# Two transformer layers on eight cores: a changed load order, WKV without a running maximum, one mean per ternary weight, and new engine orders

### What is the reference?

```python
def weight_quant(w):                       # stage b, for w_gate, w_up and w_down
    s = 1.0 / jnp.clip(jnp.mean(jnp.abs(w)), EPS, None)
    return jnp.clip(jnp.round(w * s), -1.0, 1.0) / s

def step(carry, kv_t):                     # stage c, over the 64 places of a sequence
    p, q, o = carry
    kt, vt = kv_t
    no = jnp.maximum(o, u + kt)
    A, E = jnp.exp(o - no), jnp.exp(u + kt - no)
    y = (A * p + E * vt) / (A * q + E)
    no2 = jnp.maximum(w + o, kt)
    A2, E2 = jnp.exp(w + o - no2), jnp.exp(kt - no2)
    return ((A2 * p + E2 * vt, A2 * q + E2, no2), y)

x = x + attention(layernorm(x), ctx)       # a
x = x + ternary_ffn(layernorm(x))          # b: rms_norm(silu(x Wg) * (x Wu)) Wd
x = x + wkv(w, u, layernorm(x), ctx)       # c
x = x + qdot(gelu(qdot(x, wg[0])) * qdot(x, wg[1]), w_linear)   # d, operands in e4m3
```

### What does the change do?

- Loads: the first half of the gating weight becomes the first of the large loads, ahead of w_gate; the second half follows the tail.
- WKV: the running maximum goes. The key less a growth (place times the positive part of w) goes through exp once into the scan, with the factor exp of w's negative part; the term of the present place has an exp of its own, held between two bounds.
- Ternary weights: each weight has its own row sum, matmul and mean, and is rounded once its own is there.
- Steps change engines: the variance of each layer norm and the scale of the up projection go from GpSimd to VectorE; the product of values and entering weights goes from GpSimd to VectorE too.
- The constants of the three fp8 weights have buffers of their own, and no longer share one that an earlier stage uses.
- The order of steps is new on all four engines; the steps of the third fp8 weight leave stages c and d.

```diff
+            sp.dma_start(raw8[:, 0, :], w_gating[:, 0:HC * D]).then_inc(E["ld_g8"], 16)
             sp.dma_start(raw[:, 0, :], w_gate).then_inc(E["ld_g"], 16)
             sp.dma_start(raw[:, 1, :], w_up).then_inc(E["ld_u"], 16)
             sp.dma_start(raw[:, 2, :], w_down).then_inc(E["ld_d"], 16)
-            sp.dma_start(raw8[:, 0:2, :].rearrange("p a n -> p (a n)"), w_gating).then_inc(E["ld_g8"], 16)
             sp.dma_start(tail[:], w_tail).then_inc(E["ld_tail"], 16)
+            sp.dma_start(raw8[:, 1, :], w_gating[:, HC * D:2 * HC * D]).then_inc(E["ld_u8"], 16)
...
-        magic = (magic_02, d_p.rearrange("p t c n -> p (t c n)"), magic_02)
+        magic = (q3[:].rearrange("p t s a d -> p (t s a d)"), w_const[:, 0, :], w_const[:, 1, :])
...
@@ TensorE: one sum for each weight
-            def w_add_rows():
+            def w_add_rows(w):
                 pe.wait_ge(E["p_set"], 5)
-                mm(bank[SUM_BANK][:, 0:3], ones[:], asum[:], start=True, stop=True)._wait_ge(E["w_abs"], 3).then_inc(E["w_sum"], 1)
+                if w:
+                    pe.wait_ge(E["w_scale"], 2 * w - 1)
+                mm(bank[SUM_BANK][:, w:w + 1], ones[:], asum[:, w:w + 1], start=True, stop=True)._wait_ge(E["w_abs"], w + 1).then_inc(E["w_sum"], 1)
...
@@ ScalarE, WKV
+            def c_enter(t):
+                act.wait_ge(E["c_k"], t + 1)
+                A.activation(c_in[:, t, 0, :, 1:SEG], c_k[:, t, :, :], ACT.Exp)._wait_ge(E["p_set"], 5).then_inc(E["c_b"], 1)
-                A.activation(c_ae[:, t, :, :, 1:SEG], c_d[:, t, :, :, :], ACT.Exp)._wait_ge(E["c_dr"], t + 1).then_inc(E["c_ae"], 1)
...
@@ VectorE, WKV: the steps that go
-            def c_exponents(t):
-                V.tensor_tensor_scan(c_o[:, t, :, :].rearrange(flat), decay[:].rearrange(flat), c_k[:, t, :, :].rearrange(flat),
-                                     NO_STATE, ALU.add, ALU.max)._wait_ge(E["c_kr"], t + 1).then_inc(E["c_or"], 1)
-            def c_carry_exponent(t):
-                    last = V.scalar_tensor_tensor(out=c_d[:, t, 0, s, :], in0=c_o[:, t, s, 0:S], scalar=wcol[:, c:c + 1],
-                                                  in1=c_o[:, t, s, 1:SEG], op0=ALU.add, op1=ALU.subtract)
-            def c_now_exponent(t):
-                V.tensor_tensor(c_D[:, t, :, :], c_D[:, t, :, :], c_o[:, t, :, 0:S], ALU.subtract)._wait_ge(E["c_ku"], t + 1).then_inc(E["c_D"], 1)
-            def c_past_and_now(t):
-                V.tensor_scalar(c_rm[:, t, 0, :, :], c_D[:, t, :, :], 0.0, -1.0, ALU.max, ALU.mult)._wait_ge(E["c_D"], t + 1)
-                V.tensor_scalar(c_rm[:, t, 1, :, :], c_D[:, t, :, :], 0.0, None, ALU.min).then_inc(E["c_rm"], 1)
-            def c_weights(t):
-                V.tensor_tensor(c_t1[:, t, 1, :, :], c_pq[:, t, 1, :, 0:S], c_AE[:, t, 0, :, :], ALU.mult)._wait_ge(E["c_Q"], t + 1).then_inc(E["c_t1"], 1)
@@ and the steps that come
+            def c_key(t):
+                V.tensor_tensor(c_k[:, t, :, :].rearrange("p (c b) n -> p c b n", b=PER),
+                                bank[3 + t][:, 0:D].rearrange("p (c b n) -> p c b n", c=DC, b=PER),
+                                grow[:].unsqueeze(2).broadcast_to([P, DC, PER, S]), ALU.subtract)._wait_ge(E["p_grow"], 1).then_inc(E["c_k"], 1)
+            def c_values_in(t):
+                V.tensor_tensor(c_in[:, t, 1, :, 1:SEG].rearrange("p (c b) n -> p c b n", b=PER),
+                                c_in[:, t, 0, :, 1:SEG].rearrange("p (c b) n -> p c b n", b=PER),
+                                ctxT[:, :, t, :].rearrange("p c (b n) -> p c b n", b=PER), ALU.mult)._wait_ge(E["c_b"], t + 1).then_inc(E["c_bv"], 1)
+            def c_bound_now(t):
+                V.tensor_scalar(c_e[:, t, :, :], c_now[:, t, :, :], NOW_LEAST, NOW_MOST, ALU.max, ALU.min)._wait_ge(E["c_now"], t + 1).then_inc(E["c_e"], 1)
+            def c_all_values(t):
+                dve.wait_ge(E["c_p"], t + 1)
+                V.tensor_tensor(c_num[:, t, :, :], c_pq[:, t, 0, :, 0:S], c_ev[:, t, :, :], ALU.add)._wait_ge(E["c_ev"], t + 1).then_inc(E["c_num"], 1)
...
@@ order of ScalarE
             w_add_columns(1, "ld_u")
-            w_add_columns(2, "ld_d")
             a_exp(0, 0)
             a_exp(0, 1)
+            w_add_columns(2, "ld_d")
             a_exp(0, 2)
             a_exp(0, 3)
...
@@ order of TensorE
             b_turn_hidden(1, 0)
-            c_turn(0)
             b_turn_hidden(1, 1)
             b_down(1)
+            c_turn(0)
             c_turn(1)
...
@@ order of VectorE
             a_take_queries_turned(1)
+            w_powers(0)
             a_maxima(0, 0)
...
             a_low(1, 2)
+            w_powers(2)
+            w_mean(2)
             a_low(1, 3)
             a_sum(0)
+            w_constants(2)
...
-            w_powers(2)
-            c_exponents(0)
-            w_constants(2)
-            c_carry_exponent(0)
...
@@ order of GpSimd, from the first weight on
+            w_put_on(0, 0)
+            w_take_off(0, 0)
+            rates()
...
-            w_put_on(2, 1)
-            w_put_on(2, 2)
-            variance(1, "d")
             root(1, "d")
-            w_put_on(2, 3)
-            w_take_off(2, 0)
-            w_take_off(2, 1)
-            w_take_off(2, 2)
-            w_take_off(2, 3)
```

More of the change, by code:

```diff
@@ L33 @@
 HUGE = 3.0e38
-NO_STATE = -1.0e38
+NOW_LEAST, NOW_MOST = math.exp(-80.0), math.exp(60.0)
 SEG = S + 1
@@ L125, in build @@
         wcol = tail[:, T_W:T_U]
-        ucol = tail[:, T_U:T_ALL]
+        ucol = tail[:, T_U:T_N]
+        ramp = tail[:, T_N:T_ALL]
         wgT = tern[:, 0, :].rearrange("p (i h) -> p i h", i=DC)
@@ L169, in build @@
         NS = DC * PER
-        decay = sb("decay", [P, NS, SEG])
+        keep = sb("keep", [P, NS, SEG])
+        grow = sb("grow", [P, DC, S])
+        wless = sb("wless", [P, DC])
+        wmore = sb("wmore", [P, DC])
+        wkeep = sb("wkeep", [P, DC])
+        unow = sb("unow", [P, DC])
         c_x = b_c
-        c_k = sb("c_k", [P, TILES, NS, SEG])
-        late = sb("late", [P, 2 * TILES * NS * SEG + TILES * NS * SEG + 10 * TILES * NS * S])
+        c_k = sb("c_k", [P, TILES, NS, S])
+        c_in = sb("c_in", [P, TILES, 2, NS, SEG])
+        late = sb("late", [P, TILES * (2 * NS * SEG + 5 * NS * S)])
         used = [0]
@@ L178, in late_part @@
             return late[:, used[0] - size:used[0]]
[L180 to L183, removed]
         c_pq = late_part(TILES * 2 * NS * SEG).rearrange("p (t a s n) -> p t a s n", t=TILES, a=2, s=NS)
[L185 to L190, removed]
+        c_now = late_part(TILES * NS * S).rearrange("p (t s n) -> p t s n", t=TILES, s=NS)
+        c_e = late_part(TILES * NS * S).rearrange("p (t s n) -> p t s n", t=TILES, s=NS)
+        c_ev = late_part(TILES * NS * S).rearrange("p (t s n) -> p t s n", t=TILES, s=NS)
+        c_den = late_part(TILES * NS * S).rearrange("p (t s n) -> p t s n", t=TILES, s=NS)
+        c_num = late_part(TILES * NS * S).rearrange("p (t s n) -> p t s n", t=TILES, s=NS)
+        c_rd = c_now
         c_y = sb("c_y", [P, TILES, DC, P])
@@ L273, in _ @@
             G.memset(ones[:], 1.0)
[L274 to L277, removed]
+            G.memset(c_in[:, :, :, :, 0], 0.0)
+            G.memset(keep[:, :, 0], 0.0)
+            G.memset(keep[:, :, 1:SEG], 1.0).then_inc(E["p_set"], 1)
             for b in range(PER):
@@ L295, in a_bias, with rates, keeps @@
                 G.tensor_tensor(x_all[:, t, :], x_all[:, t, :], bo, ALU.add)._wait_ge(E["ld_tail"], 16).then_inc(E["a_xb"], 1)
-            def decays():
-                pool.wait_ge(E["ld_tail"], 16)
+            def rates():
+                G.tensor_scalar(wless[:], wcol, 0.0, None, ALU.min)._wait_ge(E["ld_tail"], 16)
+                G.tensor_scalar(wmore[:], wcol, 0.0, None, ALU.max).then_inc(E["p_w"], 1)
+                G.tensor_tensor(unow[:], ucol, wmore[:], ALU.add)._wait_ge(E["p_w"], 1).then_inc(E["p_w"], 1)
                 for c in range(DC):
-                    last = G.tensor_scalar(decay[:, c * PER:(c + 1) * PER, 1:SEG], decay[:, c * PER:(c + 1) * PER, 1:SEG],
-                                           0.0, wcol[:, c:c + 1], ALU.mult, ALU.add)
+                    last = G.tensor_scalar(grow[:, c, :], ramp, wmore[:, c:c + 1], None, ALU.mult)
+                last.then_inc(E["p_grow"], 1)
+            def keeps():
+                pool.wait_ge(E["p_set"], 5)
+                for c in range(DC):
+                    last = G.tensor_scalar(keep[:, c * PER:(c + 1) * PER, 1:SEG], keep[:, c * PER:(c + 1) * PER, 1:SEG],
+                                           wkeep[:, c:c + 1], None, ALU.mult)
                     if c == 0:
-                        last._wait_ge(E["p_set"], 5)
-                last.then_inc(E["p_decay"], 1)
+                        last._wait_ge(E["p_wk"], 1)
+                last.then_inc(E["p_keep"], 1)
             def w_put_on(w, h):
@@ L370, in _ @@
+            w_take_off(0, 0)
+            rates()
+            w_put_on(0, 1)
             a_bias(0)
-            decays()
```

(182 more changed lines are left out.)

157 lines of the change are left out of this document (59 added, 98 removed).

### Where does the old version spend its time?

How to read it: one execution, slowest core, us unless ns; L and a number is a source line. 1 busy time by engine, 2 the same in 40 slices (tenths; PEclk the granted TensorE clock), 3 DMA queues, 4 the chain that set the end, 5 groups by cost and what they waited for, 6 DMA issues and landing times.

```text
span 102.9 us, 1558 instructions; the slowest of 8 cores (101.2 to 102.9 us)
## 1 busy us (share of the span) xinstructions
PE 71.1 (69%) x482; PEld 38.8 (38%) x486; DVE 78.8 (77%) x156; ACT 53.9 (52%) x96; POOL 57.9 (56%) x87
## 2 busy tenths in 40 slices
PE   3945789992698897660698944990299458679960
PEld 1333534431276644220234512520234136558530
DVE  0305668911999999915899769999999996899971
ACT  0896995419897979369863421463033143324010
POOL 6404000000067999996899699373973696996000
PEclk9999985555555559999556996559655965555799
DMA  1999999999993000000000000000000000000003
GB/s 36 155 249 262 312 319 370 296 271 350 311 336 145 0 0 0 0 0 0 3 0 0 6 0 0 0 0 0 0 0 0 0 0 0 0 3 0 6 0 102
DMA packets 2602, 9.08 MB, mean 88 GB/s; under 512 B 417, under 2 KB 1314, under 8 KB 1954
## 3 DMA queue, kind: packets, MB, share of 16 engines
q1 hardware_dynamic: 2160, 8.78, 28.3%
q10 hardware_dynamic: 434, 0.20, 0.7%
HBM read 8.72 MB, written 0.26 MB: 87 GB/s over the span
## 4 chain that ended last, share of the span: by engine, by line
DVE 33%; DMA 17%; POOL 15%; ACT 12%; issue 9%; PE 7%; SPq 3%; DVEq 0%; POOLq 0%; ACTq 0%
DMA raw<-in_w_down 17%; POOL raw L309 5%; POOL w L314 4%; PE bank L611 3%; ACT raw L827 3%; DVE late L1162 3%; DVE soft L1187 3%; DVE late L1131 2%; DVE soft L1183 2%; DVE late L1124 2%; DVE q L1062 2%; DVE soft L1029 2%; ACT w L820 2%; DVE a_x L980 2%; PE bank L442 2%
## 5 line engine op out<-in xcount | busy, mean ns | idle before, releaser
L442 PE MATMUL bank<-zeros 128*128 128x512 bf16 x66 | 24.1, 516 | 2.5 <-POOL eps L269 1.8
L442 PEld LDWEIGHTS bank<-zeros 128*128 128x128 bf16 x70 | 8.7, 128 | 12.9 <-issue 10.3
L295 POOL TENSOR_TENSOR x_all<-x_all,tail 128x256 f32<-128x256 f32 x2 | 2.3, 1151 | 19.7 <-DMA tail<-in_w_tail 19.7
L309 POOL TENSOR_TENSOR raw<-raw,q 128x512 f32<-128x512 f32 x8 | 11.2, 1412 | 0.6 <-DVE q L1066 0.6
L314 POOL TENSOR_TENSOR w<-raw,q 128x512 bf16<-128x512 f32 x8 | 9.9, 1256 | 0.0
L1029 DVE TENSOR_TENSOR soft<-soft 128x512 f16<-128x512 f32 x8 | 6.4, 820 | 4.3 <-ACT soft L809 4.2
L820 ACT ACTIVATE w<-raw 128x2048 bf16<-128x2048 f32 x3 | 5.7, 1909 | 5.0 <-DMA raw<-in_w_down 3.6
L674 PE MATMUL bank<-d_xT,w 128*128 128x128 fp8e4 x64 | 7.4, 311 | 1.4 <-ACT d_xT L878 1.4
L674 PEld LDWEIGHTS bank<-d_xT,w 128*128 128x128 bf16 x64 | 6.8, 146 | 2.2 <-issue 2.1
L827 ACT ACTIVATE raw<-raw,winv 128x1024 f32<-128x1024 f32 x6 | 6.7, 1144 | 0.4 <-DVE winv L1049 0.4
L611 PE MATMUL bank<-tern,b_qT 128*128 128x512 bf16 x16 | 5.5, 502 | 1.4 <-ACT b_qT L834 1.4
(11 more groups left out here) (161 smaller groups left out, 181.7 us busy)
## 6 DMA issues: line engine op xcount, KB each, us to landing
raw<-in_w_gating SPq DMA_DIRECT2D x1, 2048.0 KB, 22.0
raw<-in_w_gate SPq DMA_DIRECT2D x1, 1024.0 KB, 9.9
raw<-in_w_up SPq DMA_DIRECT2D x1, 1024.0 KB, 12.7
raw<-in_w_down SPq DMA_DIRECT2D x1, 1024.0 KB, 17.7
raw<-in_w_linear SPq DMA_DIRECT2D x1, 1024.0 KB, 25.4
lnw<-in_ln_w SPq DMA_DIRECT2D x1, 512.0 KB, 26.0
tail<-in_w_tail SPq DMA_DIRECT2D x1, 386.0 KB, 23.1
cb<-in_consts_b SPq DMA_DIRECT2D x1, 384.0 KB, 6.9
```

The costliest lines, as they stand in the source:

```text
L309: G.tensor_tensor(raw8[:, w, part], raw8[:, w, part], magic[w][:, part], ALU.add)._wait_ge(E["w_mag"], w + 1).then_inc(E["w_add"], 1)
L442: mm(bank[at][:], zeros[:, 0:P], zeros[:], start=True, stop=True)
```

### What were the times without the change?

| what | value |
|---|---|
| median of 3 runs | 104.37 us (103.86 to 104.75) |
| profiled execution | 104.51 us, span of its slowest core 102.9 us |
| spans of the 8 cores | 101.2 to 102.9 us, granted TensorE clock 0.718 to 0.797 |
| VectorE busy | 78.8 us (77%) |
| TensorE busy | 71.1 us (69%) |
| GpSimd busy | 57.9 us (56%) |
| ScalarE busy | 53.9 us (52%) |
| share of the chain that ended last | VectorE 33%, DMA 17%, GpSimd 15%, ScalarE 12%, TensorE 7% |
| landing after its issue, w_gate, w_up, w_down | 9.9, 12.7, 17.7 us |

### Faster or slower?

The kernel now needs 6.8% less time.

The changed kernel takes 97.50 us (97.02 to 97.98) against 104.56 us before on the same chip: ratio 0.9325, 95% interval 0.9239 to 0.9411. Measured again it took 97.66 us, ratio 0.9336 (0.925 to 0.9422). The forecast was 98.1 us.

What follows compares the result with a forecast made beforehand. VectorE, nearly without a gap from 64 to 86 us, was taken to set the span there. Savings of 2.8 + 2.4 + 2.2 + 0.5 less 1.6 gave 6.3 us, so 98.1 us, range 95.0 to 101.8.

Steps and rivals of the forecast that it cites:

- Later loads, stages a and b at even: Stages a and b: w_down about 3 us later, against fewer stalls, such as ScalarE's 2.45 us wait for GpSimd's scale; net even.
- 2.8 us for the powers and constants of the linear weight: VectorE, 64 to 86 us: these steps leave its nearly gapless list, 2.17 + 0.66 = 2.8 us saved.
- 1.2 us a tile for the arithmetic of WKV: WKV on VectorE: scan, carry, plain steps and product go, cheaper ones come; 1.2 us a tile, 2.4 in all.
- 2.2 us of contention given back in WKV: WKV: VectorE forms ran long while GpSimd worked on fp8 weights; GpSimd's earlier start gives back some 2.2 us.
- 0.5 us in the last stage: Last stage: GpSimd's 4.78 us of subtractions go, beside which VectorE's steps ran longer; perhaps 0.5 us saved.
- 1.6 us for the later start: Start of WKV: first key turned after the down projection, exp's table load in the path; about 1.6 us lost.
- The route to a slower kernel: w_down 5 us later, passed on whole by ScalarE, and GpSimd slowing VectorE in stages a and b: about 105.5 us; slower 0.04.

### Why was the prediction right in its sum, and where its steps failed?

The forecast was 98.1 us and the kernel took 97.5. The sum held; several of its terms did not, and that their errors cancelled is luck.

**The main cause.** Two edits count almost only together, and make about half of the 7 us: WKV without its running maximum, and the lists of the last two stages changed around it (the variances on VectorE instead of GpSimd, GpSimd's product ahead of a root that it does not need, the second tile turned back ahead of the other tile's up projection). In the kernel before, the rewrite alone gave 0.5 us (104.24 to 103.75) and left WKV as long as it was (21.28 us against 20.98), the lists alone gave nothing (104.25 to 104.26), both together 3.4 us (104.44 to 101.02). Taken out of the changed kernel, the lists alone cost 3.7 us (97.66 to 101.33, on two chips); the rewrite was not taken out of it. The mechanism is a bottleneck that moves. Before, VectorE was busy for 19.9 of the 20 us from 64 to 84 us, so waits in the other lists cost little. With the rewrite alone it was busy for 16.6 us there, and stood 1.40 us waiting for GpSimd and then 2.56 us for TensorE.

The other half: the changed kernel with the linear weight's steps late took 98.71 us, against 101.02 us for the kernel before with rewrite and lists. These two differ in the loads, the means per weight, the steps that changed engines in stages a and b, and the orders ahead of WKV and in stage d, so together those are worth about 2.3 us; the linear weight's early place is worth about 1.1 us more. They ran on different chips and their intervals reach 0.8% and 0.5% to either side, so these two shares are rough, the 1.1 us lies within the noise, and how the 2.3 us divide was not run.

**Later loads, stages a and b at even.** The forecast put w_down 3 us later, to be won back by fewer stalls. Even was right: WKV starts at 65.65 us against 65.86. The size of the delay was not: w_down landed 0.5 us later, though the two weights ahead of it came 2.7 us later. And a cost was missing. The first sum of the attention stage starts at 40.46 us instead of 35.25. Ahead of it VectorE now works on the other two fp8 weights (2.18, 1.37 and 2.17 us), with GpSimd's steps beside it (the eight subtractions on the probabilities took 1267 ns instead of 820). With GpSimd's 24 steps cut to one column the sum starts at 35.12 us, though VectorE's steps still stand ahead of it. So nearly the whole delay comes with GpSimd's steps and not with VectorE's own move. Against it, the stalls that the forecast named did shrink: ScalarE's wait of 2.45 us for GpSimd's scale became one of 0.41 us for VectorE's. The 2.17 us of powers also no longer stood ahead of WKV. That these and the tighter order make up the balance is read from the traces, not shown by a run.

**2.8 us for the powers and constants of the linear weight, which leave the stretch from 64 to 86 us.** Mis-sized as a gain of the whole: with these steps, and GpSimd's eight, put back, the kernel lost only 1.1 us. In the changed kernel VectorE waits 1.35 us for TensorE in just that gap, so a good part of the 2.17 us would have run in a wait, and moved early it costs time in the attention stage. This reason is argued from the changed kernel's trace; no trace of the kernel with the steps put back shows it.

**1.2 us a tile for the arithmetic of WKV.** The steps that go and come were priced rightly; the step that failed was to read the difference as time saved by itself. Alone the rewrite took 6.0 us off VectorE's busy time and 0.5 us off the kernel. That what leaves the busiest engine's list shortens the span holds only up to the next wait in another engine's list.

**2.2 us of contention given back in WKV.** Largely wrong. The long forms are still there: scans of 1.65 us beside others of 0.69, each held until GpSimd's step ended. With GpSimd's 24 steps cut to one column WKV took 14.1 us instead of 16.5, so some 2.4 us are still being paid. The forecast saw that GpSimd starts earlier and took its steps to be gone from WKV. But the linear weight's steps left only stage d: five of them still stood in WKV, where before there were four weight steps.

**0.5 us in the last stage.** Far too small: stage d fell by 2.6 us (13.97 to 11.36). Before, GpSimd's four subtractions on the linear weight (4.78 us) stood beside two pairs of VectorE steps:

```profile
90.27 1.74 DVE L1183 TENSOR_SCALAR soft<-soft 128x768 uint16<-128x768 uint16 x2
91.93 2.42 DVE L1187 TENSOR_SCALAR soft<-soft 128x768 bf16<-128x768 bf16 x2
```

With GpSimd's last seven steps moved out of stage d, the same pairs took 0.48 us each. But the gain is only net if the steps go where they do not hold VectorE up. Moved from stage d into WKV they took 3.2 us off the one and put 3.0 us on the other, and the kernel stayed the same (101.02 and 100.63 us).

**1.6 us for the later start.** The waits are there, but not for the table load. VectorE waits 1.35 us for TensorE's down projection of the second tile right ahead of the key's step, and 0.33 us for the first entering weights, 1.7 us in all. The exp's table load (1.28 us) ran at 64.48 us while ScalarE had nothing else to do, and ended 0.3 us ahead of the end of the key's step. No run moved the key alone, so what the whole kernel loses by these waits stays open.

So a gain of lists that the forecast did not name (2.7 us on top of the rewrite) and a last stage that was underrated by 2.1 us made up for gains in WKV that did not come as written. The route to a slower kernel that the forecast named was half real: GpSimd's steps did hold up the attention stage, but w_down came 0.5 us later and not the 5 us of that route.

### What carries over to other kernels?

Before crediting work that leaves the busiest engine, read the other engines' lists over the same stretch: find the first step there that stands behind something it does not need, and price that wait as if the busy engine were already done. Rewrite and reorder then have to be judged together, since each alone may measure as nothing.

Where GpSimd and VectorE both read SBUF, an idle stretch of GpSimd is not a free place for its work. What counts is whether VectorE is idle beside it, or runs a step that keeps its length there, as the reciprocals did at 1.74 us. The Trainium skill's advice for running the two side by side, in "SBUF — State Buffer", section "Summary: rules for kernel authors", is: "Schedule whichever is off the critical path". With seven steps moved from one busy stretch of VectorE into another, 3.2 us were gained and 3.0 lost.

### What did the runs show that was not expected?

- All of GpSimd's adding and subtracting costs the changed kernel some 9 us (97.66 to 88.68 with one column each), in a kernel whose chain has GpSimd at 1%. The chain books that time under VectorE, as steps that look long.
- Reciprocals of 128x256 took 1.74 us each in every run, with GpSimd's steps cut to a column too. They alone are 3.5 us of a WKV of 14 to 21 us.
- In the attention stage of the changed kernel GpSimd's own steps are long as well: 1.60 us and 2.13 us for forms that take 1.15 us in quiet stretches. Both sides lose there.
- TensorE's granted clock was 0.65 from 84 to 102 us before and 0.91 from 84 us to the end after, but it is not what made stage d shorter. In the kernel before, the eight cores were granted from 0.64 to 0.93 from 85 to 101 us, and stage d took 13.95 to 13.98 us on all of them.
